# New setup order in a one-core fused kernel: order of small loads, engine of two short chains, size of the first part

### Which function is being tuned?

```python
K = 2 * einsum('hn,hnl->hl', Ct, exp(dtA * arange(512))).real     # impulse response, 32 channels, 64 complex modes
x = x + mask_len(causal_conv(x, K) + D * x)                       # x is 64 x 32 x 512, f32
x = x + x * sigmoid(conv5(mean over len2 of x))[:, :, None]       # a gate per batch item and channel
w_eff = quantise(weight + delta) + delta                          # 512 x 512, 64 codes, a scale per 128 columns
x = x + x @ w_eff.T
x = x + einsum('bct,bcd->bdt', x, W[condition])                   # 32 x 32 per batch item
```

### What was edited?

- x, and the two parameter arrays that only the first 32 partitions need, are loaded ahead of most other small inputs; lora_B and lora_A come on ScalarE's queue.
- The eight repeated squares of the decay and two single squares run on ScalarE; the coefficients, before on GpSimd, run on VectorE.
- The factors of the response are made for 8 and then 24 channels, the response for 8, 8 and 16 instead of 16 and 16. The D term is added after the channels' matmuls.
- x groups 12 to 15 are turned after the first part of the response. The first pair's Hankel rows are loaded channel by channel.
- The normalising of the weights stands behind the blocks of pairs 2, 3 and 4; two merges stand ahead of the first threshold pass. After the passes 8 merges are done instead of 6.

```diff
 PI2_A, PI2_B, PI2_C = 6.28125, 1.9350051879882812e-3, 3.0199159819e-7
 NB = 4
-X_AT = (4, 6, 10, 14)
-X_EVAC_AT = (1, 4, 6, 10, 14)
+X_AT = (6, 9, 12)
+FACTOR_PARTS = ((0, 8), (8, 32))
+K_PARTS = ((0, 8), (8, 16), (16, 32))
+EARLY_MERGES = 2
 MERGES = (2, 2, 2)
 PARTS = (0, 1, 2)
 TURN_WEFF, LOWER_WEFF = 11, 12
...
+        def k_columns(h0, h1):
+            bank, first = (psA, 0) if h0 < H // 2 else (psB, H // 2)
+            return bank[0:AS, (h0 - first) * RS:(h1 - first) * RS]
...
         def _(sp):
-            sp.dma_start(lns[:, 1:1 + N], bass.AP(log_A_real.tensor, 0, [[0, GB], [N, H], [1, N]])).then_inc(S["in_lns"], 16)
-            sp.dma_start(bim[:, :], bass.AP(A_imag.tensor, 0, [[0, GB], [N, H], [1, N]])).then_inc(S["in_imag"], 16)
-            sp.dma_start(cin[:, :, :], bass.AP(C.tensor, 0, [[0, GB], [2 * N, H], [2, N], [1, 2]])).then_inc(S["in_c"], 16)
-            sp.dma_start(lb[:, :, :], lora_B.rearrange("(t p) r -> p t r", p=P)).then_inc(S["in_lb"], 16)
-            sp.dma_start(la[:, :], lora_A).then_inc(S["in_la"], 16)
+            sp.dma_start(lns[0:H, 1:1 + N], log_A_real).then_inc(S["in_lns"], 16)
+            sp.dma_start(bim[0:H, :], A_imag).then_inc(S["in_imag"], 16)
             for g in range(NG):
                 sp.dma_start(xrows[:, g, :], x_rows[g]).then_inc(in_x[g], 16)
+                if g == 7:
+                    sp.dma_start(cin[0:H, :, :], C).then_inc(S["in_c"], 16)
+            sp.dma_start(condi[:, :], bass.AP(cond.tensor, 0, [[0, NK], [1, B]])).then_inc(S["in_cond"], 16)
+            sp.dma_start(wall[:, :], cond_W.rearrange("k c d -> k (c d)")).then_inc(S["in_wall"], 16)
+            sp.dma_start(dcol[:, :], D.rearrange("(o h) -> o h", o=1)).then_inc(S["in_d"], 16)
+            sp.dma_start(w_in[:, :, :], weight.rearrange("(t p) i -> p t i", p=P)).then_inc(S["in_w"], 16)
             for k, lengths in enumerate((len_conv, len_gate)):
                 sp.dma_start(leni[:, k, :], bass.AP(lengths.tensor, 0, [[0, P], [1, B]])).then_inc(S["in_len"], 16)
-            sp.dma_start(w_in[:, :, :], weight.rearrange("(t p) i -> p t i", p=P)).then_inc(S["in_w"], 16)
+            sp.dma_start(cwt[:, :], bass.AP(conv_w.tensor, 0, [[0, P], [1, TAPS]])).then_inc(S["in_cw"], 16)
             sp.wait_ge(S["consts"], 1)
             sp.dma_start(kpad[:, L:PAD], zpad[:, :]).then_inc(S["pad_written"], 16)
             sp.wait_ge(S["pad_written"], 16)
             for i in range(NPAIR):
-                if i % (NPAIR // 2) == 0:
-                    sp.wait_ge(k_written[i // (NPAIR // 2)], 16)
+                for k, (h0, _) in enumerate(K_PARTS):
+                    if 2 * i == h0:
+                        sp.wait_ge(k_written[k], 16)
                 if i >= NSLOT:
                     sp.wait_ge(S["turned"], i - NSLOT + 1)
-                sp.dma_start(hank[:, i % NSLOT, :, :], hankel_rows(i)).then_inc(in_hank[i % NSLOT], 16)
+                if i == 0:
+                    sp.dma_start(hank[:, 0, 0, :], hankel_rows(0)[:, 0, :]).then_inc(S["first_hank"], 16)
+                    sp.dma_start(hank[:, 0, 1, :], hankel_rows(0)[:, 1, :]).then_inc(in_hank[0], 16)
+                else:
+                    sp.dma_start(hank[:, i % NSLOT, :, :], hankel_rows(i)).then_inc(in_hank[i % NSLOT], 16)
                 if i == 6:
                     sp.wait_ge(S["sel_eye"], 1)
                     sp.dma_start(wsel_dram[:, :], wsel[:, :]).then_inc(S["sel_written"], 16)
...
+            g.tensor_scalar(ident[:, :], diff[:, :], 0.0, None, ALU.is_equal).then_inc(S["ident_ready"], 1)
             g.tensor_scalar(tri[:, :], diff[:, :], 0.0, None, ALU.is_le)
-            g.tensor_scalar(ident[:, :], diff[:, :], 0.0, None, ALU.is_equal)
             g.memset(zpad[:, :], 0.0)
             g.memset(ones[:, :], 1.0)
...
-            pool.wait_ge(S["drow_zero"], 1)
             pool.wait_ge(S["in_d"], 16)
-            g.tensor_scalar(drow[:, :, 0], dcol[:, :], 1.0, None, ALU.add).then_inc(S["drow_ready"], 1)
...
             g.tensor_scalar(onehot[:, :], condf[:, :], pcol[0:NK, 0:1], None, ALU.is_equal).then_inc(S["sel_oh"], 1)
-            aa, bb = ex[0:H, 4, 1:1 + N], bim[0:H, :]
-            em, ep, q = pm[:, 11, :], pp[:, 2, 0:N], pm[:, 13, :]
-            E = pm[:, 14:16, :]
-            aE, bE, G, c0G, c1G = pm[:, 16:18, :], pm[:, 18:20, :], pm[:, 20:22, :], pm[:, 22:24, :], pm[:, 0:2, :]
-            pool.wait_ge(S["trig_done"], 2)
-            link(g.tensor_tensor(q, pm[:, 6, :], pm[:, 6, :], ALU.mult))
-            pool.wait_ge(S["params"], 2)
-            g.tensor_tensor(pm[:, 15, :], ep, pm[:, 5, :], ALU.mult)
-            link(g.tensor_tensor(q, q, ep, ALU.mult))
...
-            link(g.tensor_tensor(bE, E, bb.unsqueeze(1).to_broadcast([H, 2, N]), ALU.mult))
-            g.tensor_tensor(pm[:, 20, :], pm[:, 19, :], pm[:, 16, :], ALU.subtract)
-            link(g.tensor_tensor(pm[:, 21, :], pm[:, 18, :], pm[:, 17, :], ALU.add))
-            pool.wait_ge(S["inv_ready"], 2)
-            link(g.tensor_tensor(G, G, pm[:, 10, :].unsqueeze(1).to_broadcast([H, 2, N]), ALU.mult))
-            pool.wait_ge(S["in_c"], 16)
-            g.tensor_tensor(c0G, G, cin[0:H, :, 0].unsqueeze(1).to_broadcast([H, 2, N]), ALU.mult)
-            link(g.tensor_tensor(c1G, G, cin[0:H, :, 1].unsqueeze(1).to_broadcast([H, 2, N]), ALU.mult))
-            g.tensor_tensor(pp[:, 0, N:], pm[:, 23, :], pm[:, 0, :], ALU.subtract)
...
             a = nc.scalar
-            act.dma_start(lns[:, 0:1], bass.AP(log_dt.tensor, 0, [[0, GB], [1, H], [1, 1]])).then_inc(S["in_lns"], 16)
             act.dma_start(lns[:, 1 + N:].rearrange("p (t g) -> p t g", t=4),
                           scale_log.rearrange("(t p) g k -> p t (g k)", p=P)).then_inc(S["in_lns"], 16)
+            act.dma_start(lns[0:H, 0:1], log_dt.rearrange("(h o) -> h o", o=1)).then_inc(S["in_lns"], 16)
             act.dma_start(cb[:, :], bass.AP(codebook.tensor, 0, [[0, P], [1, NCODE]])).then_inc(S["in_cb"], 16)
+            act.dma_start(lb[:, :, :], lora_B.rearrange("(t p) r -> p t r", p=P)).then_inc(S["in_lb"], 16)
+            act.dma_start(la[:, :], lora_A).then_inc(S["in_la"], 16)
             act.wait_ge(S["consts"], 1)
-            a.activation(warm[:, :], pcol[:, :], ACT.Tanh).then_inc(S["warm"], 1)
-            act.dma_start(condi[:, :], bass.AP(cond.tensor, 0, [[0, NK], [1, B]])).then_inc(S["in_cond"], 16)
-            act.dma_start(wall[:, :], cond_W.rearrange("k c d -> k (c d)")).then_inc(S["in_wall"], 16)
...
-            def kernels_out(k, bank):
+            def kernels_out(k):
                 act.wait_ge(S["k_done"], k + 1)
-                hs = slice(k * H // 2, (k + 1) * H // 2)
-                a.copy(ksb[:, hs, ::-1], bank[0:AS, :].rearrange("a (h r) -> a h r", r=RS)).then_inc(S["ksb_ready"], 1)
+                h0, h1 = K_PARTS[k]
+                a.copy(ksb[:, h0:h1, ::-1], k_columns(h0, h1).rearrange("a (h r) -> a h r", r=RS)).then_inc(S["ksb_ready"], 1)
                 act.wait_ge(S["ksb_ready"], k + 1)
-                act.dma_start(bass.AP(kpad, k * (H // 2) * PAD, [[RS, AS], [PAD, H // 2], [1, RS]]),
-                              ksb[:, hs, :]).then_inc(k_written[k], 16)
+                act.dma_start(bass.AP(kpad, h0 * PAD, [[RS, AS], [PAD, h1 - h0], [1, RS]]),
+                              ksb[:, h0:h1, :]).then_inc(k_written[k], 16)
             def delta_evac(t):
                 act.wait_ge(S["delta_done"], t + 1)
-                a.copy(dlt[:, t, :], psX[t % 2][:, :]).then_inc(S["delta_sb"], 1)
+                a.copy(dlt[:, t, :], x_banks[t][:, :]).then_inc(S["delta_sb"], 1)
...
+            def square(k):
+                act.wait_ge(S["pow_chain"], k + 1)
+                a.activation(sq[:, k, :], par[:, 2, :] if k == 0 else sq[:, k - 1, :], ACT.Square).then_inc(S["pow_chain"], 1)
+            x_evac(0)
+            x_evac(1)
             act.wait_ge(S["lbT_done"], 1)
-            a.mul(lbT[:, :], psB[0:R, :], 0.5).then_inc(S["lbT_sb"], 1)
-            for g in range(X_EVAC_AT[0]):
-                x_evac(g)
+            a.mul(lbT[:, :], psX[0][0:R, :], 0.5).then_inc(S["lbT_sb"], 1)
+            x_evac(2)
+            x_evac(3)
             act.wait_ge(S["tanh_in"], 1)
             a.activation(pm[:, 7, :], pm[:, 0, :], ACT.Tanh, scale=0.5).then_inc(S["tanh_done"], 1)
-            for g in range(X_EVAC_AT[0], X_EVAC_AT[1]):
+            act.wait_ge(S["warm"], 1)
+            a.activation(warm[:, :], quarter_rad[:, :], ACT.Sin).then_inc(S["warm"], 1)
+            act.wait_ge(S["in_imag"], 16)
+            a.activation(pm[:, 9, :], bim[0:H, :], ACT.Square).then_inc(S["ab_sq"], 1)
+            a.activation(pm[:, 8, :], ex[0:H, 4, 1:1 + N], ACT.Square).then_inc(S["ab_sq"], 1)
+            for g in range(4, 7):
                 x_evac(g)
             act.wait_ge(S["trig_in"], 1)
             a.activation(pm[:, 6, :], pm[:, 4, :], ACT.Sin, scale=0.5).then_inc(S["trig_done"], 1)
```

(240 more changed lines are left out.)

### What did one profiled run look like?

The page is one execution under the profiler, slowest core; times in us unless marked ns, Lnnn a source line. Parts: engine busy times, 40 slices in busy tenths (PEclk is TensorE's granted clock), DMA queues, the critical chain, the costliest instruction groups (busy, mean ns, idle before and its releaser), DMA issues.

```text
span 145.8 us, 2084 instructions
## 1 busy us (share of the span) xinstructions
PE 127.1 (87%) x707; PEld 105.2 (72%) x707; DVE 110.5 (76%) x242; ACT 66.9 (46%) x114; POOL 36.8 (25%) x56
## 2 busy tenths in 40 slices
PE   0089999947599999999999599996999999999991
PEld 0058535732499999989999478884888888888891
DVE  2599999599999999999577895479955555573451
ACT  1237995626996763739995500070222111111122
POOL 7020796004018553629735400000000000000000
PEclk9999995698579999999999999999999999999999
DMA  0889971004989997593600000000032211133313
GB/s 7 213 286 396 375 261 64 0 4 100 341 253 293 277 275 173 186 275 101 202 4 0 0 0 4 0 0 0 0 122 92 79 72 72 72 144 144 144 72 144
DMA packets 14587, 19.12 MB, mean 131 GB/s; under 512 B 5570, under 2 KB 5730, under 8 KB 14578
## 3 DMA queue, kind: packets, MB, share of 16 engines
q1 hardware_dynamic: 13020, 18.83, 39.5%
q10 hardware_dynamic: 1558, 0.18, 0.8%
HBM read 14.47 MB, written 4.54 MB: 130 GB/s over the span
## 4 chain that ended last, share of the span: by engine, by line
PE 65%; DVE 19%; ACT 4%; DMA 4%; SPq 3%; issue 2%; DVEq 0%; ACTq 0%
PE psC L936 14%; PE psC L945 10%; PE psC L948 10%; PE psC L953 8%; PE psC L853 6%; DVE quant L722 5%; DMA xrows<-in_x_dram 4%; PE psX L846 3%; DVE xT L709 3%; ACT nrm L404 2%; DVE quant L749 2%; DVE msk L719 2%; DVE g_lo L765 2%; PE psX L966 1%; PE psX L969 1%
## 5 line engine op out<-in xcount | busy, mean ns | idle before, releaser
L936 PE MATMUL psC<-xT,toep 128*128 128x256 f32 (+3 forms) x256 | 40.9, 321 | 0.7 <-ACT toep L434 0.5
L936 PEld LDWEIGHTS psC<-xT,toep 128*128 128x128 f32 x256 | 38.6, 197 | 2.9 <-issue 0.8
L461 ACT ACTIVATE y_hi<-psC,gate 128x512 fp32r<-128x512 f32 (+1 forms) x16 | 10.3, 661 | 31.7 <-PE psC L953 12.0
L808 DVE SCALAR_TENSOR_TENSOR y_lo<-psC,gate,y_hi 128x512 fp32r<-128x512 f32 (+1 forms) x16 | 11.4, 715 | 17.1 <-ACT y_hi L461 17.1
L945 PE MATMUL psC<-mt_hi,x_hi 128*128 128x512 f32 (+1 forms) x64 | 21.7, 381 | 1.5 <-ACT x_hi L414 1.5
L948 PE MATMUL psC<-mt_lo,x_hi 128*128 128x512 f32 (+1 forms) x64 | 21.9, 382 | 0.0
L438 ACT COPY toep<-hank 128x1024 f32<-128x1024 f32 x15 | 15.5, 1042 | 3.1 <-DMA hank<-kpad 1.8
L953 PE MATMUL psC<-mt_hi,x_lo 128*128 128x512 f32 (+1 forms) x64 | 16.0, 378 | 0.0
L945 PEld LDWEIGHTS psC<-mt_hi,x_hi 128*128 128x128 f32 x64 | 11.9, 188 | 4.1 <-ACT x_hi L414 1.6
L414 ACT CAST x_hi<-xT 128x512 fp32r<-128x512 f32 x16 | 9.8, 619 | 10.0 <-DVE xT L709 10.0
L709 DVE COPY_PREDICATED xT<-keep,psC 128x512 f32<-128x512 int32 x16 | 11.3, 723 | 4.0 <-PE psC L936 3.8
(11 more groups left out here) (224 smaller groups left out, 188.4 us busy)
## 6 DMA issues: line engine op xcount, KB each, us to landing
hank<-kpad SPq DMA_DIRECT2D x16, 512.0 KB, 4.7
xrows<-in_x_dram SPq DMA_DIRECT2D x16, 256.0 KB, 5.9
out_dram<-osb SPq DMA_DIRECT2D x8, 256.0 KB, 2.1
out_dram<-quant SPq DMA_DIRECT2D x8, 256.0 KB, 2.0
w_in<-in_L_cond_weight_dram SPq DMA_DIRECT2D x1, 1024.0 KB, 8.8
wsel_dram<-wsel SPq DMA_DIRECT2D x1, 256.0 KB, 5.0
wrows<-wsel_dram SPq DMA_DIRECT2D x4, 64.0 KB, 3.6
lb<-in_L_cond_lora_B_dram SPq DMA_DIRECT2D x1, 128.0 KB, 4.4
```

What stands on the lines that cost most here:

```text
L461: a.activation(y_hi[:, g % 4, part], y_bank(g, step)[:, part], ACT.Copy, scale=gate[:, g:g + 1]).then_inc(S["y_hi_sb"], 1)
L808: v.scalar_tensor_tensor(y_lo[:, g % 4, part], y_bank(g, step)[:, part], gate[:, g:g + 1], y_hi[:, g % 4, part].bitcast(F32), ALU.mult, AL ...
L936: last = m.matmul(psC[i % 4][:, o:o + n], toep[:, i % NSLOT, j, d * P:(d + 1) * P], xh[:, 0:n // GB, :], start=(d == 0), stop=(d == NC - 1 ...
```

### How fast was the old version?

| | us |
|---|---|
| median of 3 runs | 148.65 (147.93 to 149.14) |
| profiled execution | 148.57 |
| its span | 145.8 |
| TensorE (PE) busy | 127.1 (87%) |
| VectorE (DVE) busy | 110.5 (76%) |
| ScalarE (ACT) busy | 66.9 (46%) |
| GpSimd (POOL) busy | 36.8 (25%) |

### Did it help?

Slower: a run takes 12.5% more time than it did.

The changed kernel took 166.75 us (166.24 to 166.90, 4 runs), the kernel before 148.29 us (147.67 to 149.14, 4 runs) on the same chip: a ratio of 1.125, 95% interval 1.120 to 1.131. The change made the kernel 18.5 us slower. The span of the profiled execution went from 145.8 to 164.3 us.

The account below looks back on a forecast made before the run. The prediction took TensorE to bound the convolution, with the setup's end setting its start. Its sum was 0 at the weights plus 1 us in the tail, so 149.6 us, range 146.2 to 151.5.

Parts of the forecast that it names:

- The start of the convolution, predicted at 33.5: End of the setup: the convolution would begin at 33.5 instead of 38.85, some 5.3 us sooner.
- The factors were forecast at 27: In the setup: the first factors of the response would be ready at about 27 instead of 30.2.
- The normalising ends 10.5 us behind the start of the convolution, and the passes end 23 to 24 us later: Threshold chain: the last normalised quarter comes at 44, and VectorE's passes end at 67 to 68.
- 0 at the weights: Before pair 11: TensorE turns the finished weights at about 67.5, as before, so the earlier start gains 0 us.
- About 1 us in the tail: After the convolution: five sums of the mean left instead of three make the transposes of the means wait about 1 us.
- The forecast's rival, 146.3 us: Normalising ends at 41 or 42, passes at 65, keeping 2.5 us: 146.3 us; chance of over 1% faster 0.28.

### Why was the prediction wrong?

The prediction was 149.6 us, range 146.2 to 151.5; measured were 166.75. It said that the convolution would start 5.3 us sooner, that this gain would be lost again at the finished weights, and that 1 us would be added in the tail. Of the 18.5 us that were measured, 11.9 are there when the weights are turned, 4.3 are added from there to the end of the convolution, 1.8 up to the transposes of the means, and 0.5 behind them.

**The main cause** is two changes of order, of similar weight, which together make 13.1 of the 18.5 us. First, the three small loads (condition, its weights, D) stand behind all of x, and TensorE has the matmuls that need them ahead of the work that the response needs: with these loads issued early the changed kernel took 160.83 us instead of 166.75, 5.9 us less. Second, ScalarE normalises the weights behind the blocks of pairs 2, 3 and 4, so that VectorE's threshold passes start 10 us behind the convolution: with the normalising and the merges back in their old order too, it took 153.66 us, another 7.2 less. Undone the other way round the steps are alike: the normalising alone in its old place gave 160.59 us, 6.2 less, and the loads then 6.9. Of that single execution 1.7 us lie behind the last copy, where no other kernel has them; without them the two steps are about 7.9 and 5.2 us (estimates). With the last x groups ahead of the response as well, the old place of the normalising was worth 9.6 us (160.78, one run, to 151.17). With both undone 5.6 us stay. They lie in the start of the convolution, 44.52 against 38.85, and 2.5 us of them go away when two delta products and x groups 12 to 15 stand ahead of the response again (151.17 us).

**The start of the convolution, predicted at 33.5, was 45.85.** This is the step that failed, and most of the error. It was summed along the response's own data: factors, store, load, turning. The factors were forecast at 27; with early loads they came at 28.3, so this part of the data path was costed nearly right. (They were 1.9 us earlier than the 30.2 of before. The coefficients hardly were: they were ready at 24.3 instead of 24.5, but TensorE took them at 24.4 instead of 27.2, and the first part has 8 channels instead of 16.) In the changed kernel they came at 33.4: 6.4 us later than forecast, of which 5.1 went away with early loads. From the factors to the start 6.5 us were forecast and 12.4 measured: the first Hankel row, requested at 36.80, had landed at 40.5 and lay 4.6 us until ScalarE turned it, and the other 1.3 us are the path itself, mis-sized. So of the 12.35 us by which the start was late, some 9.7 are what the sum left out, the work that stands in front of these steps in each engine's program:

- TensorE stood for the one-hot from 18.2 to 23.9 (5.70 us). The products behind it, at the lower clock, took it to 31.2, where the coefficients, ready at 23.5, were at last transposed. The 5.70 us have two parts: the condition and its weights had landed by 20.4 (6.8 to 7.1 us from issue), and the cast and the comparison take 0.9 us, so the one-hot could have been ready at about 21 (an estimate); the rest is GpSimd's D + 1, which took 5.17 us instead of 0.3. No run separates the two. With the selection's matmuls moved behind the response, and the one-hot still at 24.7, the factors came at 28.1: the wait was one of order.
- ScalarE stores the second and third part of the response before it turns the first row around. These parts waited in TensorE behind two delta products and four x groups, 7.4 us at the lower clock. Even with early loads ScalarE sent the last part at 38.70 and turned the first row at 39.05, 10.7 us behind the first factors.

**"The normalising ends 10.5 us behind the start of the convolution, and the passes end 23 to 24 us later": right, nearly to the number.** The first pass started 9.8 us behind, and the passes and the adding took from 55.69 to 79.25, 23.6 us. In three other kernels with this order it was 9.4, 9.9 and 11.3 us to the first pass and then 23.6 us each time. With the old order it was 1.7 us in three kernels, and 2.6 in the kernel before.

**"0 at the weights": wrong, as a result of the first step.** The chain hangs on the start. At 33.5 it would have ended at 67.5, where the kernel before turned its weights anyway (67.39); at 45.85 it ended at 79.3, 11.9 us late. The forecast sum left the chain no slack, so nearly all of the 12.35 us of the start went into the time.

**Between the finished weights and the end of the convolution nothing was forecast; it was 4.3 us.** TensorE waited 1.12 us for pair 11's Toeplitz block: ScalarE turns it behind a step that waits 5.16 us for the same finished weights. The rest is the clock. TensorE's granted clock was 1.00 until 78, 0.98 to 80 and 0.50 from 80 to 86, after it had stood for most of 76 to 80. That is the 1.2 GHz level, and pair 11 took 4.93 us instead of 2.52: 2.4 us more, paid again in each kernel whose weights came late (4.93, 4.93, 4.85, 4.67 us) and in none of the four whose weights were ready (2.52 us). The Trainium skill, in "TensorE: Matmul & The Clock Gate", Part 1, lists two states for this clock, 1.2 and 2.4 GHz. This trace agrees, as its stretches of steady state read 0.50 or 1.00.

**"About 1 us in the tail": right in kind, somewhat small at 1.8.** VectorE waited 1.43 us for GpSimd's last mask and TensorE 1.73 us for the sums of the means. With 6 merges instead of 8 at the end of the passes, neither wait is there.

The forecast's rival, 146.3 us, leaves out this 1 us of the tail: 148.65 less 2.5 plus 1 is about 147. It changes nothing here.

**Left open.** With loads, normalising and x groups all put back in order, 3.2 us stay between 151.17 us and the kernel before. In the profiled execution (152.24 us, the slowest of four) the convolution starts 3.2 us later than before. TensorE begins the first part of the response at 31.90 instead of 30.34, 1.6 us later, and works on the three parts for 4.8 us instead of 3.2 on the two, another 1.6; the granted clock was 0.50 there from 32 to 36, and 1.00 in the kernel before from 30 to 34. Argued, not shown: the first 1.6 us come from the selection, 1.93 us, which stands ahead of the response here and behind it before, and from a wait of 1.46 us for the coefficients. The kernel with the selection put last as well was not run.

### What carries over to other kernels?

Before an early result is counted as a gain, look at what stands ahead of each of its steps in the program of the engine that does it: a matmul whose small input comes late blocks everything behind it, and a store of parts that nobody needs yet blocks the turning of the one that is needed. If two chains share an engine, such as the blocks of a convolution and the normalising that a later stage waits for, ask which chain has slack; here the chain that had little (3.3 us before) was put behind the other. And when a small load moves behind a big one, follow its consumers to the end: loads of 4 KB and 64 KB that landed some 11 us later than before cost 5.9 us, and the factors, where the loads were early, came only 1.9 us sooner than before.

### What did the runs show of the hardware?

- A GpSimd instruction on one partition of 32 elements took 5.17 us in the changed kernel, from 17.82 to 22.99, and 0.30 us at 10.09 with the loads early. In the kernel with the selection's matmuls put behind the response the same instruction took 0.35 us at 17.84, and the next one, a cast of 16 x 64 that took 0.28 us in the changed kernel, 3.52 us from 20.21. In that stretch VectorE works without a gap, mostly on instructions with two inputs in SBUF. The Trainium skill, in "SBUF — State Buffer", section "Who interferes with whom", says that such an instruction contends with a GpSimd instruction that reads SBUF, and that the order of issue decides which of the two is blocked. That would fit, but the longest VectorE instruction in the stretch took 1.21 us, so a block for one instruction does not make 5.17 us, and no run isolated it.
- TensorE's granted clock fell to 0.50 in the kernel before too, from about 22 to 28, although TensorE was busy all the time from 16 to 28: this fall followed no wait. The same four records of delta products took 1.98 us at the upper level (at 15.05 in the kernel before) and 3.78 us at the lower one (at 27.48 in the changed kernel).
